# Feed-forward weights prepared inside the attention stage, ScalarE normalising in the feed-forward stage, and expert weights split in the agents' stage

**Profile.** The page is one execution under the profiler, slowest core; times in us unless marked ns, Lnnn a source line. Parts: engine busy times, 40 slices in busy tenths (PEclk is TensorE's granted clock), DMA queues, the critical chain, the costliest instruction groups (busy, mean ns, idle before and its releaser), DMA issues. The chain is left out here.

```text
span 802.7 us, 10748 instructions
## 1 busy us (share of the span) xinstructions
PE 620.7 (77%) x3627; PEld 479.4 (60%) x3627; DVE 471.5 (59%) x1071; ACT 216.3 (27%) x450; POOL 191.3 (24%) x251
## 2 busy tenths in 40 slices
PE   3899736898898998989636564785987888888984
PEld 3566524686776777758525452443776767677773
DVE  1388853876786667776657987528565332222236
ACT  4122101342341513324012333001510233333410
POOL 4145560210000100000001110103011365656410
PEclk9999965999999999999967776575997999999998
DMA  6211050000000000000070000001100122222265
GB/s 183 66 44 49 25 138 1 1 1 1 1 1 1 1 2 1 1 1 1 9 267 1 1 0 0 1 0 59 60 1 27 36 90 80 86 80 86 66 213 161
DMA packets 27607, 36.97 MB, mean 46 GB/s; under 512 B 4774, under 2 KB 22950, under 8 KB 27558
## 3 DMA queue, kind: packets, MB, share of 16 engines
q1 hardware_dynamic: 23334, 24.78, 10.2%
q0 software_dynamic: 4224, 11.54, 4.6%
HBM read 25.95 MB, written 10.35 MB: 45 GB/s over the span
## 5 line engine op out<-in xcount | busy, mean ns | idle before, releaser
L2226 DVE TENSOR_TENSOR f_hg<-ps,f_si 128x192 f32<-128x192 f32 x43 | 15.4, 357 | 97.4 <-ACT f_si L2034 63.4
L510 PE MATMUL ps<-b_x_hi,wa_hi 128*128 128x288 f32 x192 | 57.9, 302 | 5.8 <-DVE b_qk L915 5.8
L511 PE MATMUL ps<-b_x_lo,wa_hi 128*128 128x288 f32 x192 | 57.2, 298 | 0.0
L512 PE MATMUL ps<-b_x_hi,wa_lo 128*128 128x288 f32 x192 | 57.0, 297 | 0.0
L2286 POOL DMA_INDIRECT f_xg<-x_rows,r_src_i x43 | 41.8, 971 | 54.0 <-PE ps L1891 27.7
L1920 PE MATMUL ps<-w,f_ht 96*128 x172 | 49.5, 412 | 2.9 <-ACT f_ht L2046 2.9
L2294 POOL DMA_INDIRECT y_rows<-f_yo,r_dst_i x43 | 42.5, 988 | 29.6 <-ACT f_yo L2041 20.0
L725 PE MATMUL ps<-b_qk 64*128 64x160 f32 (+2 forms) x384 | 41.2, 331 | 7.5 <-DVE b_x_lo L932 5.9
L900 DVE TENSOR_TENSOR b_a<-ps,decay 128x1024 f32<-128x1024 f32 x32 | 38.4, 1219 | 12.8 <-PE ps L725 12.8
L838 ACT CAST b_y_hi<-b_yt 128x256 fp32r<-128x256 f32 x32 | 13.0, 405 | 119.2 <-DVE b_yt L887 119.2
L510 PE MATMUL ps<-w_hi,f_x_hi 128*128 x86 | 34.0, 396 | 13.2 <-DVE f_x_lo L2162 13.1
(11 more groups left out here) (371 smaller groups left out, 1616.3 us busy)
## 6 DMA issues: line engine op xcount, KB each, us to landing
...
```

What stands on the lines that cost most here:

```text
L510: nc.tensor.matmul(out, x_hi, w_hi, start=start, stop=False)
L511: nc.tensor.matmul(out, x_hi, w_lo, start=False, stop=False)
L512: return nc.tensor.matmul(out, x_lo, w_hi, start=False, stop=stop)
L2226: V.tensor_tensor(hg[:, u, :].rearrange("p (k m) -> p k m", k=2)[:, :, 0:HE // 2], ps[:, 2 + u, 0:HE].rearrange("p (k m) -> p k m", k=2), ...
```

**Old kernel.**

| | us |
|---|---|
| median of 3 runs | 801.14 (798.23 to 808.1) |
| profiled execution, its own time | 804.4 |
| span of that execution, first to last instruction | 802.7 |
| feed-forward stage, 399.1 to 501.2 of the span | 102.1 |
| agents' stage, 501.2 to 545.5 | 44.3 |

**Task.**

```python
h = h + _L0_attn_ref(_layernorm(h), ...)             # linear attention
h = h + _L0_ffn_ref(_layernorm(h), L0_ffn_weight)    # ternary feed-forward
h = h + _L1_attn_ref(_layernorm(h), w_qkv, w_conv1)  # agents
h = h + _L1_ffn_ref(_layernorm(h), ...)              # mixture of experts

def _L0_ffn_ref(x, weight):
    xh = x @ H                                       # 256x256 Hadamard matrix
    scale = clip(max|xh| over a row, 1e-5) / 7
    xq = clip(round(xh / scale), -8, 7) * scale
    s = clip(mean|weight| over a row, 1e-5)
    wq = where(weight/s > 0.5, 1, where(weight/s < -0.5, -1, 0)) * s
    return einsum('bsi,oi->bso', xq, wq)

def _L1_attn_ref(x, w_qkv, w_conv1):                 # c = 256
    q, k, v = x @ w_qkv.T, cut into three
    agent = einsum('bnc,c->bn', q, w_conv1)
    agent_attn = softmax(einsum('bn,bnc->bc', agent * c**-0.5, k))
    agent_v = softmax(einsum('bc,bnc->bn', agent_attn, v))
    return softmax(agent[:, :, None], -1) * einsum('bn,bnc->bc', agent_v, v)[:, None, :]
```

**Patch.** Four things are moved.

1. The preparation of the feed-forward weights leaves the feed-forward stage. Its five loads are issued at the head of the attention stage; VectorE's part `ffn_weights` stands in attention's step -1 behind `norm(1)`, TensorE's part between `scores(0, 0)` and `spread_out(0)`, ScalarE's copies behind `split_x(1)`, and VectorE's `ffn_split` in step 0 behind `norm(2)`. TensorE waits for ScalarE's copies at the head of step 0. The results live on in `ffw`, `ub`, `identb` and `roundc`; in the mixture, which has no use for them, these buffers stand in for two of the gather buffers, an output buffer and the split rows.
2. In the feed-forward stage both normalisings go from VectorE to ScalarE, as one activation with a scale (`rstd`) and a bias (`shift` = -mean times `rstd`). VectorE makes -mean (`nmu`), and GpSimd, after the power, multiplies the two. Variances are taken one step earlier than before.
3. The order of the parts in a step is new on every engine; `add` and the agents' parts come one step later.
4. The rounding of the expert weights (ScalarE) and their subtraction go to the agents' stage, the subtraction to GpSimd; VectorE's four `fold` copies move from the head of that stage to behind `w8`.

```diff
+    if nmu is not None:
+        nc.vector.tensor_scalar(nmu, mv[:, 0:len(tiles), 0:1], -1.0, None, ALU.mult)
     nc.vector.tensor_scalar(ve[:, 0:len(tiles)], mv[:, 0:len(tiles), 1:2], LN_EPS, None, ALU.add).then_inc(var_done, 1)
...
+            for n, t in (("ffn_w", wf), ("hadamard", hraw), ("Wq1", wq1)):
+                sp.dma_start(t[:], ins[n].rearrange("(c p) n -> p c n", p=P)).then_inc(w_in, 16)
+            for c in range(FC):
+                sp.dma_start(w1c[:, c:c + 1], ins["w_conv1"].rearrange("(c p a) -> c p a", p=P, a=1)[c]
+                             ).then_inc(w_in, 16)
...
+            def ffn_weights():
+
+                pe.wait_ge(gate_read, 1)
+                pe.wait_ge(tern_ready, 1)
+                turned = ps[:, 6, :].bitcast(BF16)
+                for ic in range(FC):
+                    for oc in range(FC):
+                        mm = nc.tensor.transpose(turned[:, ic * D + oc * P:ic * D + oc * P + P],
+                                                 tern[:, oc, ic * P:(ic + 1) * P], identb[:])
+                mm.then_inc(tern_turned, 1)
+                pe.wait_ge(pool_prep, 3)
+                for oc in range(FC):
+                    nc.tensor.matmul(ps[:, 7, oc * P:(oc + 1) * P], ones[:], diag[:, oc, :], start=True, stop=True)
...
             def step(b, s1, s2, s3):
+                if b == 0:
+                    pe.wait_ge(rows_read, 2)
+                    pe.wait_ge(ternt_ready, 1)
...
                     denominators(b + 1)
                     scores(b + 1, 0)
+                    if b == -1:
+                        ffn_weights()
                     spread_out(b + 1)
...
+                if b == -1:
+                    act.wait_ge(tern_turned, 1)
+                    nc.scalar.copy(tern_t[:], ps[:, 6, :].bitcast(BF16)[:, 0:FC * D].rearrange(
+                        "p (c f) -> p c f", c=FC)).then_inc(ternt_ready, 1)
+                    act.wait_ge(rows_done, 1)
+                    nc.scalar.copy(wrow[:], ps[:, 7, 0:D]).then_inc(rows_read, 1)
+                    nc.scalar.copy(ub[:], ps[:, 7, D:2 * D]).then_inc(rows_read, 1)
...
+            def ffn_weights():
+                dve.wait_ge(w_in, 16 * (3 + FC))
+                dve.wait_ge(pool_prep, 1)
+                nc.vector.memset(roundc[:], ROUND)
+                step = Steps(dve, prep, 0)
+                nc.vector.tensor_copy(identb[:], ident[:])
+                step(nc.vector.tensor_reduce(wabs[:], wf[:], AX.X, ALU.add, apply_absolute_value=True))
+                step(nc.vector.tensor_scalar(wsc[:], wabs[:], 1.0 / D, 1e-5, ALU.mult, ALU.max))
+                for s, f in enumerate((0.5, -0.5)):
...
+                for c in range(FC):
+                    last = nc.vector.tensor_scalar(tneg[:, c, :], wf[:, c, :], wlim[:, c, 1:2], None, ALU.is_lt)
+                step(last)
+                for c in range(FC):
+                    last = nc.vector.scalar_tensor_tensor(out=tern[:, c, :], in0=wf[:, c, :], scalar=wlim[:, c, 0:1],
+                                                          in1=tneg[:, c, :], op0=ALU.is_gt, op1=ALU.subtract)
+                last.then_inc(tern_ready, 1)
+                for c in range(FC):
+                    nc.vector.tensor_scalar(diag[:, c, :], ident[:], wsc[:, c:c + 1], None, ALU.mult)
+                    last = nc.vector.tensor_scalar(w1b[:, c, :], ones[:], w1c[:, c:c + 1], None, ALU.mult)
+                    last.then_inc(pool_prep, 1)
...
+            def ffn_split():
+                nc.vector.tensor_copy(had, hraw[:])
+                dve.wait_ge(rows_read, 2)
+                dve.wait_ge(ternt_ready, 1)
+                step = Steps(dve, ternt_ready, 1)
+                step(nc.vector.tensor_tensor(tern_t[:], tern_t[:], wrow[:].rearrange(
+                    "p (a f) -> p a f", a=1).to_broadcast([P, FC, D]), ALU.mult))
+                step(nc.vector.tensor_copy(tw_hi, tern_t[:]))
+                nc.vector.tensor_tensor(tw_lo, tern_t[:], tw_hi.bitcast(F32), ALU.subtract)
...
+                if b == -1:
+                    ffn_weights()
+                if b == 0:
+                    ffn_split()
...
+            for b in steps:
+                if on(b + 3):
+                    turn_x(b + 3)
+                if on(b + 2):
+                    turn_q(b + 2)
+                if on(b + 3):
+                    rotate(b + 3)
+                if on(b + 2):
+                    ternary(b + 2)
+                if on(b):
                     agent_sums(b)
...
+            def norm(b):
+                act.wait_ge(rstd_done, 2 * b + 2)
+                ge(act, x_turned, b)
+                for t in range(NT):
+                    last = nc.scalar.activation(xn[:, t, :], hres[:, NT * b + t, :], ACT.Identity,
+                                                bias=shift[:, b % 2, t, :], scale=rstd[:, b % 2, t, :])
+                last.then_inc(xn_done, 1)
...
+            def agent_norm(b):
+                act.wait_ge(rstd3_done, 2 * b + 2)
+                for t in range(NT):
+                    last = nc.scalar.activation(x3[:, NT * b + t, :], hres[:, NT * b + t, :], ACT.Identity,
+                                                bias=shift3[:, t, :], scale=rstd3[:, t, :])
+                last.then_inc(x3_done, 1)
+            for b in steps:
+                if on(b + 3):
+                    norm(b + 3)
+                if on(b + 2):
+                    scaled_rows(b + 2)
+                if on(b + 3):
+                    round_x(b + 3)
+                if on(b):
+                    agent_norm(b)
+                if on(b + 2):
+                    copy_q(b + 2)
...
-                dve.wait_ge(rstd3_done, b + 1)
-                for t in range(NT):
-                    last = nc.vector.tensor_scalar(x3[:, NT * b + t, :], hres[:, NT * b + t, :], mv3[:, t, 0:1],
-                                                   rstd3[:, t, :], ALU.subtract, ALU.mult)
-                last.then_inc(x3_done, 1)
...
-            def split_w1(b):
-                dve.wait_ge(w_rounded, b + 1)
-                nc.vector.tensor_tensor(part_of(g["w1_lo"], b), part_of(g["w1raw"], b),
-                                        part_of(g["w1_hi"], b).bitcast(F32), ALU.subtract)
...
+            norm_sums(0)
+            for b in steps:
+                if on(b + 2):
                     scale(b + 2)
-                if s1:
-                    norm_sums(b + 3)
-                if s2:
+                if on(b + 4):
+                    norm_sums(b + 4)
+                if on(b + 2):
                     quantise(b + 2)
-                if s1:
-                    norm(b + 3)
-                if s3:
+                if on(b + 1):
+                    add(b + 1)
+                if on(b + 3):
+                    split_x(b + 3)
+                if on(b + 1):
                     agent_norm_sums(b + 1)
-                if s1:
-                    split_x(b + 3)
-                if s3:
-                    agents(b + 1)
-                if s2:
-                    add(b + 2)
-                if s4:
-                    split_w1(b)
-
-            skewed4(step, NGR)
+                if on(b):
+                    agents(b)
...
+            def root(b):
+                pool.wait_ge(var_done, b + 1)
+                ge(pool, xn_done, b - 1)
+                nc.gpsimd.tensor_tensor(rstd[:, b % 2], ve[:, b % 2], mh, ALU.pow).then_inc(rstd_done, 1)
+                pool.wait_ge(rstd_done, 2 * b + 1)
+                nc.gpsimd.tensor_tensor(shift[:, b % 2], nmu[:, b % 2], rstd[:, b % 2], ALU.mult).then_inc(rstd_done, 1)
...
+            for b in steps:
+                if b > -3 and on(b + 4):
+                    root(b + 4)
+                if on(b + 1):
+                    agent_root(b + 1)
...
+            for b in range(NGR):
+                pool.wait_ge(w_rounded, b + 1)
+                nc.gpsimd.tensor_tensor(part_of(g["w1_lo"], b), part_of(g["w1raw"], b),
+                                        part_of(g["w1_hi"], b).bitcast(F32), ALU.subtract)
...
+            def round_w1(b):
+                nc.scalar.copy(part_of(g["w1_hi"], b), part_of(g["w1raw"], b)).then_inc(w_rounded, 1)
+            round_w1(0)
+            round_w1(1)
             act.wait_ge(dve_done, 1)
             nc.scalar.activation(ex[:], ps[0:B, 4, 0:D], ACT.Exp, bias=mx[:, 0:1],
                                  accum_out=su[:, 0:1]).then_inc(act_done, 1)
+            for b in range(2, NGR):
+                round_w1(b)
...
-            for q in range(NQ):
-                rows = slice(q * TXT, q * TXT + TXT)
-                last = nc.vector.tensor_copy(fold[rows, :], ident[rows, rows])
-            last.then_inc(text_done, 1)
             nc.vector.tensor_scalar(arow[:], ps[0:B, 7, 0:D], float(D) ** -0.5, None, ALU.mult).then_inc(sums_read, 1)
...
             nc.vector.tensor_scalar(w8[:], ps[0:B, 6, 0:D], rs[:, 0:1], None, ALU.mult).then_inc(dve_done, 1)
+            for q in range(NQ):
```

(10 more changed lines are left out.)

248 lines of the change are left out of this document (86 added, 162 removed).

**Outcome.** New time over old: 0.9754, so faster.

The changed kernel took 783.44 us (median of 5 runs, 777.77 to 784.33) against 801.14 (798.23 to 808.1): a ratio of 0.9754, with a 95% interval from 0.9722 to 0.9786. The forecast was 782, in a range from 772 to 793. The profiled execution took 777.77 us, with a span of 775.8.

What follows compares the result with a forecast made beforehand. VectorE was taken to bound the feed-forward stage and a chain the agents' stage; feed-forward -28.4, attention +3.0 and agents' stage +6.2 gave -19.2, so the median goes from 801.14 to 782 us, range 772 to 793.

Steps and rivals of the forecast that it cites:

- head, to the first `scale`: Feed-forward stage's start: with the weights ready early, `rotate(0)` starts at 407.6 instead of 415.95, -8.4 us.
- first two steps: Feed-forward stage: the first two steps take 16.6 us together instead of 22.66, -6.0 us.
- three middle steps: Feed-forward stage: VectorE's work sets steps of 9.4 us instead of 13.53, -12.4 us for three.
- tail: Feed-forward stage, from the last `scale` to the end: 17.8 us instead of 19.4, -1.6 us.
- attention: Attention stage: the added preparation of the feed-forward weights costs +3.0 us, between 1.5 and 5.
- agents' stage: Agents' stage: VectorE's `fold` copies wait for GpSimd's subtractions and delay the row sums, +6.2 us.
- TensorE at 1.2 GHz: Rival, feed-forward stage: TensorE's 11.7 us sets the step, saving -10 in all, kernel 791 us; chance 0.17.
- Both terms (1.6 and 1.4): Attention: TensorE's weight products cost 1.6 us, VectorE's `ffn_split` and cast of `had` make `phi(1)` 1.4 late.
- Each copy waits for one subtraction: Agents' stage: each VectorE `fold` copy waits for GpSimd's running subtraction, the next starting before the next copy; 3.06 us each.
- ScalarE's casts +0.4: Head of the agents' stage: two roundings of 1.26 us ahead of the exponential give 0.4 us back.
- the copies slip through: Rival, agents' stage: copies pass between subtractions or need no port; stage 2.05 us shorter, kernel 774; chance 0.15.
- the one on GpSimd's own time: Rival: GpSimd's subtractions set the agents' stage; from 8.8 us each they eat the 25.4 saved elsewhere; chance 0.04.

Runs made afterwards that it cites:

- x_after: The changed kernel once more, with no edit: 779.53 us, ratio 0.9718 to the kernel before.
- x_norm: Changed kernel with both feed-forward normalisings put back from ScalarE to VectorE: 784.68 us in one run, feed-forward stage 78.04 us.
- x_add: Changed kernel with the residual `add` of a group put back to the end of its own step: 795.37 us in one run, feed-forward stage 83.53 us.
- x_late2: Changed kernel with attention's `ffn_split` moved to the last step and TensorE's weight products behind the spreading of the reciprocals: 778.68 us, ratio 0.9707 to the kernel before.
- x_gap3: Changed kernel with GpSimd's fourth subtraction waiting for VectorE's `fold` copies: 777.14 us in one run, agents' stage 44.94 us.
- x_best: x_late2 plus `fold` copies on ScalarE, all six roundings behind the exponential, GpSimd's last three subtractions behind VectorE's text-weights copy: 766.00 us, ratio 0.9545 to the kernel before.
- x_w1ff: Changed kernel with rounding and splitting of the expert weights put back into the feed-forward steps (ScalarE, VectorE): 773.39 us, ratio 0.9637 to the kernel before.

**Why the prediction was right.**

The sum was -19.2, and the three stages with a change came to between -20.0 and -20.3 in every pair of profiles. Of the medians, 782 stood against 783.44; that it came so near is in part luck, since the mixture's clock moves single runs by more than that, and the medians of the two kernels were 17.7 us apart in the first comparison and 23.6 in the second (803.17 and 779.53). The terms, from the first profile and, behind the slash, from x_after:

| term | predicted | measured |
|---|---|---|
| head, to the first `scale` | -8.4 | -8.1 / -8.1 |
| first two steps | -6.0 | -6.8 / -5.9 |
| three middle steps | -12.4 | -13.8 / -12.9 |
| tail | -1.6 | -2.3 / -2.3 |
| attention | +3.0 | +3.4 / +1.9 |
| agents' stage | +6.2 | +7.3 / +7.1 |

**Head, steps and tail.** The mechanism was right, and x_norm shows it: two normalisings of 1.05 on VectorE lengthen the step by 2.07. At the head, the first `turn_x` starts 0.85 us later in its stage (0.9 in the sum) and the rotation 3.52 behind it (3.5); no run tests the head by itself. The step was mis-sized at 9.4; it measured 8.87. The added `nmu` was put at 0.15 each; it delays the next start by 0.08 (404.03 to 404.11). The other 0.4 is the rounding up, 0.1, and starts that moved closer together: the instruction behind `c_qi` starts 0.48 us after it now, 0.70 before. The rule of the Trainium skill quoted against the edit (ScalarE: Activation LUTs, Rules for kernel authors) would have brought ScalarE level with VectorE; it speaks of 16 bits, and these rows are fp32. The measured normalising is 1.58 us for a group against VectorE's 1.05, and ScalarE is busy 35.69 of 70.92 us.

**TensorE at 1.2 GHz**, the rival with 0.17, came in part. The clock of the stage is 0.83, and in x_after single steps are 9.03, 9.15 and 9.65 us: VectorE waits 1.32 and 0.18 us for the rotation in the first two of these, and for ScalarE's `c_qm` (1.54) and `x_hi` (0.67) in the last. x_add shows that the rival could have come: without the residual's new place the clock of the stage is 0.72 again and the stage 83.5 us, though its middle steps stay at 10.3 to 10.6, under the rival's 11.7. The new place of the residual was not a term of the sum by itself, and 10.8 to 12.6 us hung on it.

**Attention.** Both terms (1.6 and 1.4) were near in the first profile, and x_late2 takes them away together. In the first profile TensorE's part came to 2.2 us at the projections behind it, of which 1.2 is at `spread_out` itself; the products between took longer at the lower clock. The splitting added 1.2. Up to that `phi`, 54.0 us into the stage, x_after's timeline is the same; the 1.5 us by which its attention is shorter come behind it.

**Agents' stage.** Here the size was near and the working was wrong in two places. "Each copy waits for one subtraction" failed: one copy waited for five of them, and in x_gap3 for two, until GpSimd's queue stopped. The row sums therefore start at 20.55 us instead of 18.9. "ScalarE's casts +0.4" failed: with the table load pushed behind them they cost 1.2 us at the exponential, and 1.5 to 2.1 by the time of `w8`, as the 5.44 of x_best and the 4.81 of x_w1ff against 6.92 show; the 0.6 between those two is TensorE's clock. With both out of the way `w8` starts 3.5 to 4.2 us earlier than the 8.97 before the change, not 2.45, since TensorE's products there got shorter too. The dearer casts and the larger gain from the copies cancelled: `w8` ends where it had been put, 7.4 us into the stage, and that was luck. The row sums gave back 1.4 against "about 1". The rival that the copies slip through, 0.15, did not come; the one on GpSimd's own time did not either, since a subtraction takes 2.88 us and not 8.8.
